# One output-projection tile issued ahead of the second down-projection tile in each window of the fused feed-forward stage

## What was changed

A set remembers which tiles have had their `stage1a` added. From the second turn of the loop on, `stage1a(2w + 2)` is added between `stage1b(2w)` and `stage2b(w - 1, 1)`, where it used to be the first thing of the next turn. `stage1a(2w + 3)` stays where it was, at the start of the next turn. In the last turn there is no further tile, and in the first there is no earlier window, so 14 of the 32 calls move. No call is added or dropped.

```diff
         otr_load(0)
         otr_load(1)
+        emitted = set()
+
+        def s1a_emit(t):
+            if t < NT and t not in emitted:
+                emitted.add(t)
+                stage1a(t)
+
         prevw = None
         for w in range(NW):
-            stage1a(2 * w)
-            stage1a(2 * w + 1)
+            s1a_emit(2 * w)
+            s1a_emit(2 * w + 1)
             if prevw is not None:
                 stage2a(prevw)
             stage1ln(2 * w)
@@ -878,6 +885,7 @@
                 stage2b(prevw, 0)
             stage1b(2 * w)
             if prevw is not None:
+                s1a_emit(2 * w + 2)
                 stage2b(prevw, 1)
             stage1b(2 * w + 1)
             prevw = w
```

## What the kernel has to compute

```python
# x: (8, 4096, 1024); 16 heads of 64; causal attention
x = x + _layernorm(attn(_layernorm(x)) @ Wo.T + bo)          # attention half
Wq1, Wq2 = _quantize(W1), _quantize(W2)                      # values -1, 0, 1
h = relu(einsum('bsd,fd->bsf', _layernorm(x), Wq1) + b1)     # f = 4096
x = x + _layernorm(einsum('bsf,df->bsd', h, Wq2) + b2)       # d = 1024
```

## Baseline

| What | Value |
|---|---|
| Time of the kernel, median of 2 runs | 3463.11 us (3362.91 and 3563.32) |
| Time of the profiled execution | 3362.13 us |
| Span of the profiled core | 3360.6 us |
| Spans of the 8 cores | 3345.1 to 3360.6 us |
| PE / ACT / DVE busy, share of the span | 79% / 56% / 30% |
| Granted PE clock, 2648.00 to 2664.10 us | 1.00 |
| Granted PE clock, 2668.20 to 2674.40 us | 0.51 |
| Granted PE clock, 2674.40 to 2690.00 us | 1.00 |

### One profiled run, no edit

One profiled execution on the slowest core, in us unless ns is written; L12 is line 12 of the kernel. 1 busy time (PEld: TensorE's weight loads), 2 busy tenths in 40 slices (PEclk: granted clock), 3 DMA queues, 4 the chain that ended last, 5 costly groups with the idle time before them and its releaser, 6 DMA issues.

```text
span 3360.6 us, 42129 instructions; the slowest of 8 cores (3345.1 to 3360.6 us)
## 1 busy us (share of the span) xinstructions
PE 2663.6 (79%) x14120; PEld 1175.4 (35%) x14120; DVE 992.9 (30%) x1704; ACT 1865.4 (56%) x2679; POOL 114.6 (3%) x189
## 2 busy tenths in 40 slices
PE   2467787697888788888888840499999999999998
PEld 0223232122222333332232210255555555555554
DVE  1665424323120444333130019411221121112211
ACT  2135575676889457778879955344343334444432
POOL 0000000000000000000000000000000000000000
PEclk9978897797999899988999975699999999999999
DMA  5332202202000111010000038300011010000100
GB/s 102 105 117 82 77 9 79 80 4 79 4 31 4 34 32 38 24 30 29 5 16 5 4 80 280 112 32 32 32 39 38 32 51 32 32 32 32 39 26 20
DMA packets 47490, 162.25 MB, mean 48 GB/s; under 512 B 6192, under 2 KB 6320, under 8 KB 45232
## 3 DMA queue, kind: packets, MB, share of 16 engines
q0 software_dynamic: 23520, 83.91, 8.8%
q1 hardware_dynamic: 23760, 75.63, 6.9%
HBM read 142.75 MB, written 25.17 MB: 50 GB/s over the span
## 4 chain that ended last, share of the span: by engine, by line
PE 52%; ACT 21%; DVE 11%; issue 10%; DMA 6%; ACTq 1%; DVEq 0%; POOL 0%; POOLq 0%; PEldq 0%; SPq 0%
ACT s_PT L514 10%; PE pSA L825 7%; PE pSB L825 7%; PE pSC L851 5%; PE pSA L479 5%; PE pSD L851 4%; PE pSB L479 3%; PE pBA L503 3%; PE pBB L503 3%; ACT s_PT L521 2%; DMA s_gbuf<-w2T 2%; PE pBA L776 2%; PE pSD L447 2%; PE pSD L429 2%; PE pBB L776 2%
## 5 line engine op out<-in xcount | busy, mean ns | idle before, releaser
L514 ACT ACTIVATE s_PT<-pBA,s_cneg 128x1024 bf16<-128x1024 f32 x512 | 581.2, 1135 | 261.5 <-PE pBA L503 261.1
L514 ACT ACTIVATE s_PT<-pBB,s_cneg 128x1024 bf16<-128x1024 f32 x448 | 508.9, 1136 | 17.5 <-PE pBB L503 17.3
L503 PE MATMUL pBA<-s_QT,s_KT 64*128 64x512 bf16 x1152 | 245.4, 417 | 246.3 <-ACT s_PT L514 230.2
L479 PE MATMUL pSA<-s_PT,s_V 128*128 128x512 bf16 x960 | 406.2, 423 | 16.7 <-DVE s_PT L531 14.4
L479 PE MATMUL pSB<-s_PT,s_V 128*128 128x512 bf16 x960 | 401.2, 418 | 0.1
L531 DVE TENSOR_TENSOR s_PT<-s_PT,s_tri 128x256 bf16<-128x256 bf16 x256 | 74.0, 292 | 670.8 <-ACT s_PT L514 564.9
L851 PE MATMUL pSC<-s_w2qT,s_hT 128*128 128x512 bf16 x1024 | 264.9, 424 | 6.4 <-ACT s_hT L831 6.4
L825 PE MATMUL pSA<-s_ln3T,s_w1qT 128*128 128x256 bf16 x2048 | 266.4, 273 | 4.3 <-ACT s_ln3T L813 4.3
L825 PE MATMUL pSB<-s_ln3T,s_w1qT 128*128 128x256 bf16 x2048 | 265.8, 272 | 0.0
L503 PE MATMUL pBB<-s_QT,s_KT 64*128 64x512 bf16 x1152 | 244.0, 416 | 23.0 <-ACT s_PT L521 5.0
L728 ACT ACTIVATE s_rstdd<-s_st2d,s_eps 128x1 f32<-128x1 f32 x96 | 27.6, 288 | 405.7 <-DVE s_st2d L726 405.5
(11 more groups left out here) (145 smaller groups left out, 2958.5 us busy)
## 6 DMA issues: line engine op xcount, KB each, us to landing
s_xb<-x SPq DMA_DIRECT2D x64, 512.0 KB, 4.0
s_gbuf<-w1Tp POOLq DMA_DIRECT2D x32, 512.0 KB, 5.3
s_gbuf<-w2T POOLq DMA_DIRECT2D x32, 512.0 KB, 4.8
s_wst<-w2T SPq DMA_DIRECT2D x32, 512.0 KB, 5.2
s_wst<-w1Tp POOLq DMA_DIRECT2D x16, 1024.0 KB, 7.3
s_xb<-x POOLq DMA_DIRECT2D x32, 512.0 KB, 3.8
y<-s_outst SPq DMA_DIRECT2D x32, 512.0 KB, 2.7
OTS<-s_OTst POOLq DMA_DIRECT2D x64, 128.0 KB, 2.4
```

Of the source, the lines that this page charges most:

```text
L479: par=par, c=c: e.matmul(pOT[:, 0:512], vsl, s_PT[bb][:, par * 512:(par + 1) * 512], start=(c == 0), stop=(c == nchunks - 1)),
L503: qb=qb: e.matmul(pST[:, par * 512:(par + 1) * 512], s_KT[par * 64: par * 64 + 64, pr * T + c * 128: pr * T + (c + 1) * 128], s_QT[qb][par ...
L514: S.add("ac", lambda e, pST=pST, bb=bb, pg=pg: e.activation(s_PT[bb][:], pST[:], AF.Exp, bias=s_cneg[:, 48 + pg:49 + pg], scale=0.125), re ...
```

## Timing with the edit

Run time went down by 2.7%.

| | before | after |
|---|---|---|
| Time, median | 3365.94 us (10 runs) | 3273.66 us (11 runs) |
| Ratio after / before, 95% interval | | 0.9732 [0.9719, 0.9744] |
| Span of the profiled core | 3360.6 us | 3274.5 us |
| PE waits for pSC to be read out | 60.1 us, 16 times | 7.1 us, 2 times |
| pSC down-projection matmuls, busy | 264.9 us | 229.5 us |

The change makes the kernel 2.7% faster: 0.0268 x 3366 = 90 us, with 86 to 95 us by the interval. The ratio compares the undisturbed runs of both kernels; some runs of each (up to 3576.34 us before, 3564.62 us after) were disturbed and are left out of it, and the median of 3463.11 us over two runs of the kernel before has one of them in it.

What follows compares the result with a forecast made beforehand. The prediction took PE to set the pace in the fused loop, with one recurring hole. From 3362 us it took off 86 us of gain and added 2 us for lost cover: 3278 us, range 3262 to 3312 us.

Steps and rivals of the forecast that it cites:

- The bound: Fused loop: PE sets the pace, with one recurring hole, waiting for pSC in all 16 windows, 60.1 us.
- The size of the gain: Hole before the second down-projection tile: filling 14 of 16 saves 14/16 of (60.1 + 38.3) = 86 us.
- The half clock goes with the hole: pSC matmuls behind the hole: once it is filled, their half clock, 38.3 us over 16 holes, goes too.
- within 2%: Fused loop: half clock stays although the hole is filled, only 53 us come off, 3309 us; chance 0.14.
- The price: Up-projection needing the last copy to s_ln3T: lost cover costs 0.15 us in each of 14 windows, 2 us.
- The way to slower: Fused loop: moved tile waits for buffers, hole stays, second 4.3 us hole opens in 14 windows, 3456 us; chance 0.03.

## Review

### Why the prediction was right, and where its terms were off

The main cause of the measured outcome: in every turn of the fused loop PE stood still for 3.4 to 4.2 us before the second down-projection tile, because that tile needs the PSUM buffer pSC and the layer norm of the first tile was still reading it; PE then ran for some microseconds at half clock. The change puts a projection tile of 4.3 us, which PE has to compute anyway, into 14 of these 16 holes. The wait fell from 60.1 us to 7.1 us and the half-clock time of the pSC matmuls by 35.4 us, and the kernel became 90 us faster (ratio 0.9732 [0.9719, 0.9744]).

**The bound.** The prediction said that PE sets the pace in the loop and that this hole is its one recurring loss. That held: after the change PE is busy for over 198 of every 200 us from 2400 to 3000 us, at a granted clock of 1.00. The only other wait that comes back in every turn is one of 0.4 us for s_hT in the first down-projection tile, 6.4 us in all before and after.

**The size of the gain.** It took 14/16 of 60.1 us of waiting and of 38.3 us of half clock, 86 us. The traces show 53.0 us of waiting and 35.4 us in the pSC matmuls, 88.4 us. The two holes that remain are cheaper than the average, so the share of 14/16 was slightly low. A third piece of 2.4 us was left out: the bias matmul ahead of the 32 large ones also runs at half clock behind the hole (14.8 us of busy time before, 12.4 us after).

**The half clock goes with the hole.** The prediction expected the half clock to go once the hole is filled. This was an assumption, and with 0.14 for "within 2%" the prediction gave its failure a real chance. It was isolated by filling the hole with 18 matmuls of no use and moving nothing: that kernel did 56.7 us more of matmul work and was still 37 us faster (ratio 0.9890 [0.9871, 0.9909]). The same load of x landed in the same place, and the clock behind stayed at 1.00, where it was 0.51 behind the empty hole. The Trainium skill, page "TensorE: Matmul & The Clock Gate", Part 1, says that "the default state is throttled, and activity releases the throttle", with 1.2 GHz and 2.4 GHz as the two levels. By that page, the trace agrees: 0.51 of 2.4 GHz is the lower level, and PE had stood still just before it.

**The price.** The prediction allowed 0.15 us a turn, 2 us in all, for the up-projection that now has one projection tile instead of two between it and the transposes whose copies it reads. The measured price is 0.3 us in one turn and nothing in the others; in the turn looked at, the last copy ends 0.14 us before the first matmul that needs it. The term was too large, and the reasoning was sound: with both tiles in the hole that cover is gone, the up-projection waits 64.3 us, and the kernel takes 3370.52 us, as much as before the change (ratio 1.0007 [0.9996, 1.0018]). Both errors point the same way, to a forecast that is too slow: a gain of 86 us instead of 90.8 us and a price of 2 us instead of 0.3 us, 6.5 us together. The sum of 3278 us came out 4 us above the measured 3273.66 us; the other 2 us are within the scatter between executions of the changed kernel (3270.25 to 3276.12 us).

**The way to slower** (3456 us) needed the moved tile to wait for its buffers, while a second hole of 4.3 us with 2.4 us of half clock opens before the up-projection. The tile never waited: its PSUM bank and its inputs were free, and it started right behind the transposes in all 14 turns. The second hole, which did open with both tiles in the old one, cost what the prediction had put on it: 59.7 us of waiting and 34.2 us in the up-projection matmuls over 14 turns, 93.9 us.

### What to carry to other kernels

When the busiest engine has a short hole that comes back in every turn, look for work that it must do anyway, whose inputs are there and whose output buffer is free, and move just as much of it as the hole is long. Then look at the place that the work came from: it was hiding a wait too, and here one tile of two could be spared and the second could not. Price a hole on PE as its length plus the slower matmuls behind it, by the difference between equal groups of matmuls with and without a hole in front (here 264.9 against 226.6 us), and take it as a mean over many holes, as single holes of the same length differ. The Trainium skill, page "Perfetto Trace Analysis", section "Optimization Strategy", reads a gap that repeats on the engine that should be saturated as a possible lack of SBUF or PSUM for the next tile; by that page, the trace agrees, with the releaser in 16 of 16 waits being the read-out of a PSUM tile that exists once.

### What the runs showed of the hardware that was not expected

- The half clock neither shrinks in proportion with the hole nor is fixed by its length. With half a projection tile in it, holes of 1.55 to 1.59 us left the 32 matmuls behind at 7.08 us, one of 1.84 us too, while those of 1.83, 1.93 and 2.08 us brought 8.77 us; the holes of 3.4 to 4.2 us before the change brought 8.4 to 10.0 us, and two of them with the same 3.69 us brought 8.38 and 10.04 us. What decides between such holes stays open. Shortening 14 holes by 2.15 us of work each, 30 us, therefore bought 64 us, twice the idle time.
- Useless work can pay: 56.7 us of matmuls whose result is thrown away made the kernel 37 us faster, as nearly all of them ran in time that was lost anyway, and the half clock behind it was gone.
- The Trainium skill, page "TensorE: Matmul & The Clock Gate", Part 1, tells of a peak-current limit that takes a die to 13/16 of the clock once three of its cores run dense matmuls, 1.95 GHz. In the profiled execution of the changed kernel the measurement says otherwise: with PE busy for over 197 of every 200 us on each of the 8 cores, the granted clock was 1.00 on all of them from 2400 to 3000 us. This holds for that stretch of that execution, where most of the matmuls have weights of -1, 0 and 1; whether the weights have to do with it, no run here shows.
